# GpSimd adds two of three key tiles of a head's exponentials ahead of TensorE's softmax sums

### What does this kernel compute?

```python
q = q * cos + _rotate_half(q) * sin
k = k * cos + _rotate_half(k) * sin
k = jnp.repeat(k, rep, axis=1)
v = jnp.repeat(v, rep, axis=1)
scores = jnp.einsum('bhqd,bhkd->bhqk', q, k) * scaling
attn = jax.nn.softmax(scores, axis=-1)
out = jnp.einsum('bhqk,bhkd->bhqd', attn, v)
```

### What was edited?

For every head GpSimd adds key tiles 0 and 1 of the exponentials into a 128x384 buffer. TensorE's sums then take two steps per group: step 0 on key tile 2, step 1 on the added pair. A group has five steps instead of six; slot 1 of a group loses its second one. The added pairs lie in memory that is free for part of an iteration (parts of xT, r1 and qlo), so GpSimd first waits for the readers of those, and the writers wait for the sums. The semaphore of the stacked heads is split, so that GpSimd need not wait for the stacked maxima.

```diff
@@ attention_phase @@
-        VALUE_STEPS = {0: (0, 1), 1: (2, 3), 2: (4,), 3: (5,)}
+        VALUE_STEPS = {0: (0, 1), 1: (2,), 2: (3,), 3: (4,)}
+        SUM_STEPS = 2
-        STACK = 16 * (2 * 6 + P // HD)
+        STACK = 16 * 2 * 6
+        MAX_STACK = 16 * (P // HD)
+        PAIR_SUM = [[part(arena, (14336 + 1536 * (g % 2) if last else (15872, 6144, 7680, 10752)[g]), [REP, SEQ])
+                     for g in range(NKV)] for last in range(2)]
@@ def values(G, q) @@
+                if q == 1:
+                    pe.wait_ge(pair_added, REP * (G + 1))
+                if q == SUM_STEPS:
                     pe.wait_ge(v_copied, NT * (b + 1))
                     wait(pe, o_ready, G)
                 for j in range(REP):
-                    w = ones[:, :] if sums else vv[:, b % 3, kt, HD * g:HD * (g + 1)]
-                    m = T.matmul(ps[HD * j:HD * (j + 1), 3 + sums, 0:SEQ], w, PT[:, (REP * G + j) % RING, kt, :],
-                                 start=(kt == 0), stop=(kt == NT - 1))
+                    bank = ps[HD * j:HD * (j + 1), 3 + sums, 0:SEQ]
+                    if q == 0:
+                        m = T.matmul(bank, ones[:, :], PT[:, (REP * G + j) % RING, NT - 1, :], start=True, stop=False)
+                    elif q == 1:
+                        m = T.matmul(bank, ones[:, :], PAIR_SUM[b == B - 1][g][:, j, :], start=False, stop=True)
+                    else:
+                        m = T.matmul(bank, vv[:, b % 3, kt, HD * g:HD * (g + 1)], PT[:, (REP * G + j) % RING, kt, :],
+                                     start=(kt == 0), stop=(kt == NT - 1))
@@ ScalarE, before xT is written @@
+                        wait(act, sums_done, NKV * (b - 1) + 3)
@@ VectorE, rope and q_lo @@
+                if s == 0:
+                    wait(dve, sums_done, NKV * (a - 1))
...
+                if i == 0 and a >= 1:
+                    dve.wait_ge(sums_done, NKV * (a - 1) + 1)
@@ GpSimd @@
+            def add_pair_of_tiles(b, n):
+                g, N = n // REP, NH * b + n
+                if n % REP == 0:
+                    if g == 0 or b == B - 1:
+                        pool.wait_ge(stacked[1], STACK * (b + 1))
+                    if b == B - 1:
+                        wait(pool, sums_done, NKV * b + g - 1 if g >= 2 else 0)
+                    elif g in (1, 2):
+                        pool.wait_ge(q_ready, NT * (b + 2))
+                        pool.wait_ge(kv_ready, NT * (b + 2))
+                    elif g == 3:
+                        pool.wait_ge(heads_turned, NTILE * (b + 2))
+                pool.wait_ge(probs_ready, N + 1)
+                G.tensor_tensor(PAIR_SUM[b == B - 1][g][:, n % REP, :], PT[:, N % RING, 0, :], PT[:, N % RING, 1, :],
+                                ALU.add).then_inc(pair_added, 1)
...
+                    if main and n != 0:
+                        add_pair_of_tiles(b, n)
                     if prev2 and n == 7:
                         places(d)
                     if prev2 and n == 0:
                         inverse_deviation2(d)
+                    if main and n == 0:
+                        add_pair_of_tiles(b, n)
```

More of the change, by code:

```diff
@@ L628, in attention_phase @@
         stacked = [sem(f"stacked{i}") for i in range(2)]
+        max_stacked = [sem(f"max_stacked{i}") for i in range(2)]
+        pair_added = sem("pair_added")
         raw_scores, max_ready = sem("raw_scores"), sem("max_ready")
@@ L737, in stack_max @@
                     sp.dma_start(QT[SPLIT:QR, heads, :].rearrange("p h (s j q) -> p h s j q", s=NT, q=HD)[:, :, :, j, :]
-                                 .bitcast(F32), mrow[HD * j:HD * j + NH // 2, half, :, :]).then_inc(stacked[half], 16)
+                                 .bitcast(F32), mrow[HD * j:HD * j + NH // 2, half, :, :]).then_inc(max_stacked[half], 16)
             def load_shared_weights():
@@ L743, in load_shared_weights @@
                     sp.wait_ge(done, count * B)
+                sp.wait_ge(sums_done, NKV * (B - 1))
                 for g, w in enumerate((sw_gate, sw_up)):
@@ L858, in scores @@
                     pe.wait_ge(stacked[2 * h // NH], STACK * (b + 1))
+                    pe.wait_ge(max_stacked[2 * h // NH], MAX_STACK * (b + 1))
                 wait(pe, probs_ready, NH * b + h)
@@ L869, in values @@
                 b, g = G // NKV, G % NKV
-                kt, sums = q % NT, 1 - q // NT
+                sums = int(q < SUM_STEPS)
+                kt = q - SUM_STEPS
                 if q == 0:
@@ L874, in values @@
                     wait(pe, max_ready, 0 if G else UNITS)
-                if q == NT:
+                if q == 1:
+                    pe.wait_ge(pair_added, REP * (G + 1))
+                if q == SUM_STEPS:
                     pe.wait_ge(v_copied, NT * (b + 1))
@@ L878, in values @@
                 for j in range(REP):
-                    w = ones[:, :] if sums else vv[:, b % 3, kt, HD * g:HD * (g + 1)]
-                    m = T.matmul(ps[HD * j:HD * (j + 1), 3 + sums, 0:SEQ], w, PT[:, (REP * G + j) % RING, kt, :],
-                                 start=(kt == 0), stop=(kt == NT - 1))
-                if q == NT - 1:
+                    bank = ps[HD * j:HD * (j + 1), 3 + sums, 0:SEQ]
[6 more added lines that the diff above has]
+                                     start=(kt == 0), stop=(kt == NT - 1))
+                if q == 1:
                     m.then_inc(sums_done, 1)
-                if q == 2 * NT - 1:
+                if q == SUM_STEPS + NT - 1:
                     m.then_inc(pv_done, 1)
@@ L1054, in _ @@
                         project_out(c, OUT_SECOND[n])
-            for q in range(2 * NT):
+            for q in range(SUM_STEPS + NT):
                 values(NKV * B - 1, q)
@@ L1338, in max_row @@
                 if a >= 1:
-                    dve.wait_ge(stacked[half], STACK * a)
+                    dve.wait_ge(max_stacked[half], MAX_STACK * a)
                 V.transpose(mrow[:, half].rearrange("p s h -> p (s h)"), maxes[:, half].rearrange("p s h -> p (s h)"))\
```

### Where does the old version spend its time?

How to read it: one execution, slowest core, us unless ns; L and a number is a source line. 1 busy time by engine, 2 the same in 40 slices (tenths; PEclk the granted TensorE clock), 3 DMA queues, 4 the chain that set the end, 5 groups by cost and what they waited for, 6 DMA issues and landing times. The chain is left out here.

```text
span 1481.2 us, 23472 instructions
## 1 busy us (share of the span) xinstructions
PE 1279.1 (86%) x9192; PEld 825.2 (56%) x9192; DVE 757.2 (51%) x1667; ACT 420.4 (28%) x695; POOL 501.5 (34%) x453
## 2 busy tenths in 40 slices
PE   5196678889898989999887879999998999989995
PEld 5196434445445454646444768666665666656662
DVE  6984466657686877776764352222222322222321
ACT  2121314444444353535354421111111111111110
POOL 0000101111213434342466375333443444434434
PEclk9598769999999999999999989999999999999998
DMA  3024141312515151523270484799999999999983
GB/s 112 0 61 99 26 97 41 84 41 62 129 43 134 38 139 31 150 41 107 64 228 30 127 293 60 220 311 296 305 330 287 314 329 324 297 279 308 320 278 41
DMA packets 139829, 239.82 MB, mean 162 GB/s; under 512 B 61112, under 2 KB 81224, under 8 KB 139720
## 3 DMA queue, kind: packets, MB, share of 16 engines
q1 hardware_dynamic: 115880, 214.10, 45.5%
q0 software_dynamic: 23840, 24.23, 9.1%
HBM read 175.59 MB, written 38.90 MB: 145 GB/s over the span
## 5 line engine op out<-in xcount | busy, mean ns | idle before, releaser
L1969 POOL DMA_INDIRECT out_rows<-mo_y,mo_scatter_half x128 | 182.5, 1426 | 246.3 <-DMA out_rows<-mo_y,mo_scatter_half 160.2
L1332 DVE TENSOR_REDUCE at_maxes<-at_ps 128x1 f32<-128x384 f32 x384 | 195.3, 552 | 63.2 <-PE at_ps L894 56.2
L1100 ACT ACTIVATE bulk<-at_ps 128x1152 f32<-128x1152 f32 x128 | 144.6, 1129 | 272.5 <-PE at_ps L861 260.9
L1592 POOL DMA_INDIRECT slot_table<-at_toki,at_si x144 | 145.3, 1009 | 106.4 <-DVE at_maxes L1332 75.9
L70 PE MATMUL mo_ps<-arena_view,arena_view 128*117 128x384 f32 (+1 forms) x864 | 168.8, 344 | 1.1 <-PEq L549 1.1
L70 PEld LDWEIGHTS mo_ps<-arena_view,arena_view 128*117 128x117 f32 (+1 forms) x864 | 146.5, 179 | 14.6 <-issue 14.5
L894 PE MATMUL at_ps<-late_view,late_view 128*128 128x384 bf16 x384 | 117.0, 354 | 38.6 <-DVE at_maxes L1332 18.8
L852 PE MATMUL at_ps<-arena_view,arena_view 128*128 128x512 f32 (+1 forms) x576 | 115.1, 351 | 3.8 <-ACT arena_view L1185 2.3
L894 PEld LDWEIGHTS at_ps<-late_view,late_view 128*128 128x128 bf16 x384 | 31.3, 98 | 147.9 <-DVE at_maxes L1332 107.5
L852 PEld LDWEIGHTS at_ps<-arena_view,arena_view 128*128 128x128 f32 x576 | 90.4, 193 | 36.7 <-issue 22.3
L861 PE MATMUL at_ps<-arena_view 97*128 97x384 f32 x384 | 97.7, 364 | 6.8 <-DMA arena_view<-at_mrow 5.1
(11 more groups left out here) (218 smaller groups left out, 1827.9 us busy)
## 6 DMA issues: line engine op xcount, KB each, us to landing
bulk<-in_L_ffn_w_gate SPq DMA_DIRECT2D x32, 704.0 KB
bulk<-in_L_ffn_w_up SPq DMA_DIRECT2D x32, 704.0 KB
late_view<-in_L_ffn_w_gate SPq DMA_DIRECT2D x32, 704.0 KB
late_view<-in_L_ffn_w_up SPq DMA_DIRECT2D x32, 704.0 KB
arena_view<-arena_view SPq DMA_DIRECT2D x96, 192.0 KB
late_view<-in_L_ffn_w_down SPq DMA_DIRECT2D x32, 512.0 KB
bulk<-in_L_ffn_w_down SPq DMA_DIRECT2D x32, 512.0 KB
out_rows<-at_hr SPq DMA_DIRECT2D x8, 768.0 KB, 3.8
```

The costliest lines, as they stand in the source:

```text
L1100: A.activation(PT[:, N % RING, :, :], ps[:, 0:NT, 0:SEQ], ACT.Exp, scale=float(HD) ** -0.5)\
L1332: V.tensor_reduce(maxes[:, half, s, h:h + 1], ps[:, raw_bank(a, u), 0:SEQ], AX.X, ALU.max, negate=True)\
L1592: G.indirect_dma_start(slot_table, bass.IndirectOffsetOnAxis(ap=si[:, e % 2, m:m + 1], axis=0), toki[:, e % 2, m // TOPK:m // TOPK + 1], N ...
L1969: G.indirect_dma_start(acc_halves, bass.IndirectOffsetOnAxis(ap=scatter_half[:, half, 2 * p + e:2 * p + e + 1], axis=0), y[:, p % 2, e, co ...
```

### How long did it take before?

| what | value |
|---|---|
| time, median of 3 runs | 1471.44 us (1464.85 to 1482.06) |
| the profiled execution | 1482.99 us, span 1481.2 us |
| TensorE matmul busy | 1279.1 us, 86% |
| VectorE busy | 757.2 us, 51% |
| GpSimd busy | 501.5 us, 34% |
| granted TensorE clock, whole span | 0.939 |
| attention, 229 to 812 us: TensorE / VectorE / ScalarE / GpSimd busy | 519.92 / 407.54 / 258.37 / 198.21 us |
| line 880, sums / values matmuls | 768 records each, 87.1 / 83.2 us busy |
| line 1332, row maxima on VectorE | 384 of 552 ns |

### Faster or slower?

Change in run time: +1.1%.

| kernel | median | runs |
|---|---|---|
| before, on the same chips | 1474.11 us (1464.85 to 1482.06) | 10 |
| changed | 1489.01 us (1482.22 to 1498.89) | 10 |

The ratio is 1.0106, with a 95% interval of 1.0065 to 1.0146: about 1% slower, where 1% faster was forecast. The profiled execution of the changed kernel has a span of 1491.7 us; the medians are 14.9 us apart, the two profiled spans 10.5 us, as the profiled execution of before lies further above its median (8.9 us) than that of the changed kernel (4.5 us).

A forecast was written before the change was run, and what follows sets the result against it. TensorE was taken to pace attention, though not every slot: the routing chain through VectorE bounds slots 1 and 5 in five iterations. 19 us gained minus 5 us for adds gave 14 us, so 1457 us, range 1440 to 1475 us.

The forecast's parts named there:

- the steps taken out pay in the slots of the row maxima: Slots 9 and 13: VectorE idles 0.96 us for TensorE after slot 13's step, so two 0.85 us steps per iteration come off fully.
- the steps ahead of the routing mask pay nothing: Slots 1 and 5: steps removed, 0.83 us each, mostly only lengthen TensorE's 1.56 us wait for the routing mask.
- The three iterations without the full routing chain: First two route nothing, last prepares no next sequence: each should keep all four removed steps of 0.85 us.
- The gross gain: Attention stage: 5 x 2 + 3 x 4 = 22 steps of 0.85 us removed from TensorE, a gain of 19 us.
- VectorE shows no contention beside GpSimd: VectorE beside the 128 GpSimd adds: line 1316 takes 0.41 us with GpSimd at work and 0.41 us without.
- the wait for the adds costs 5 us: Step 1 waits for the last pair: 0.5 us in slot 4 of 8 iterations, 1 us at the end.
- strongest way to the other side: Adds behind rope sums and scatters: TensorE waits 1.5 us in 32 groups, 49 us, giving 1493 us; slower by over 1%: 0.09.
- TensorE keeps its clock: TensorE throughout attention: removed steps were priced at 0.85 us or 0.83 us each, with no term for a clock change.

### Why was the prediction wrong?

The main cause of the measured 1.0106: the adds that GpSimd took over lengthen attention by 26.5 us, while the sum steps taken off TensorE shorten it by 16.0 us. With the two steps kept and the adds left out, which leaves one key tile in three out of the softmax sums, attention took 584.9 us; it took 600.9 us before the change and 611.4 us with the change. The adds do harm in two ways: they stand in GpSimd's fixed order between TensorE and what it waits for, and they hold up VectorE's instructions that read SBUF alone. The forecast had 14 us of gain, from 19 us for the steps and 5 us for the adds.

**That the steps taken out pay in the slots of the row maxima.** It was forecast that two steps per iteration come off there in full, 1.7 us, since VectorE waits for TensorE. Right on the whole, though not iteration by iteration: without the adds slots 8 to 15 became 15.3 us shorter in all eight iterations, against 8 x 1.7 = 13.6 us. In iterations 1 to 6 it was 0.7 to 2.9 us each, in the last 3.7 us, and in the first they became 1.3 us longer. VectorE's wait behind the step of slot 13 fell from 0.96 to 0.19 us with the change.

**That the steps ahead of the routing mask pay nothing.** Right: they only lengthened the wait at the mask, from 0.87 to 2.25 us in iteration 5. Without the adds slots 0 to 7 of iterations 2 to 5 stayed at 40.5 to 41.3 us, against 40.4 to 41.5 us before. The three iterations without the full routing chain were overrated: in the first two, slots 0 to 7 became only 0.8 and 1.3 us shorter, in the last one not at all. Taken whole, these three gained 5.1 us, where 12 steps of 0.85 us, 10 us, were forecast, and the other five 10.9 us, where it was 8.5 us. The gross gain, forecast at 19 us, was 16.0 us: close, by two errors that partly cancel.

**That VectorE shows no contention beside GpSimd.** This is a step that failed: contention was put at nothing, and it was read from the wrong instruction. The forecast took a rope instruction, 0.41 us with GpSimd at work and 0.41 us without. Its inputs are a PSUM bank and one SBUF table, and after the change all 48 of this shape still take 0.41 to 0.42 us, beside an add or not. The instructions on the way to the mask read SBUF alone. The one-hot build, two SBUF inputs, took 1.67 us before and 3.69 us beside the adds; with the adds moved behind it, 1.49 us. The scaling of the gate scores, SBUF to SBUF, took 1.94 us before and 2.74 us in the changed kernel; with the adds moved beside it, it took 3.54 us, and with the adds moved behind that as well, 1.94 us again. The trace of before held the sign: its scaling took 1.94 us where the rope sum ran beside it, and 0.74 us in the last iteration, where none does:

```profile
622.09 1.94 DVE L1405 TENSOR_SCALAR late_view<-late_view,at_rsum 128x64 f32<-128x64 f32 x3
622.11 1.54 POOL L1564 TENSOR_TENSOR arena_view<-arena_view,arena_view 128x640 f32<-128x640 f32 x1 [3.04 <-DVE arena_view L1317]
...
771.80 0.74 DVE L1405 TENSOR_SCALAR late_view<-late_view,at_rsum 128x64 f32<-128x64 f32 x3
```

The Trainium skill states the rule, in "SBUF — State Buffer", section "Who interferes with whom": a VectorE instruction with two SBUF inputs contends with a GpSimd instruction that reads SBUF, one with at most one SBUF input outside the 2-port modes does not, and `tensor_scalar` can enter such a mode. The traces agree with that rule in all three cases: 1.67 to 3.69 us, 0.41 to 0.41 us, 1.94 to 3.54 us.

**That the wait for the adds costs 5 us.** This is the other step that failed. The term was mis-sized, 5 us where the adds cost 26.5 us, and looked for in the wrong slot. Half an add, 0.5 us, was put on slot 4 of each iteration, and 1 us on the end. The wait for an add in slot 4 passed 0.3 us in three iterations only, 0.75, 0.64 and, in the last, 2.96 us, and the one at the end was 2.38 us. Three other waits had no term:

- In the last iteration GpSimd has three scatters in each of slots 2 to 7, 0.97 us each with 0.30 us ahead of the next. With an add behind each three, TensorE stood 10.26 us at the second sum step, in slot 8. With three steps and no adds in this iteration alone, it took 58.6 us in place of 69.0 us, and the ratio to before went from 1.0106 to 1.0021. With the adds left in and the 18 scatters moved behind attention's loop, it took 55.1 us, but the routing behind the loop then waited for the scatters, and the whole kernel took 1.0139 of before. The forecast had this mechanism as its strongest way to the other side, but as adds behind scatters in every group and 1.5 us each; it was in the main one group and 10 us.
- The rope sum, which TensorE needs for the head turns, stood behind two adds and the output part in the iteration after the first: it began at 309.04 us where VectorE was done at 306.23 us. With the adds of heads 4 and 5 behind it, these slots took 33.9 us in place of 36.75 us.
- The mask, through the contention above: the wait of TensorE's matmuls at it was 0.87 us before, 2.25 us with the steps out and no adds, and 3.92 us with the adds, in iteration 5.

**That TensorE keeps its clock.** The forecast took TensorE's durations at the clock of before; this term it put at nothing. Behind the wait of 3.92 us, scores that took 0.77 us at the same place before took 1.31 us. The granted clock of the 26 us around it was 0.80, against 0.87 before; that is 3.6 us more at 1.2 GHz. A delay of 2 us in the mask went with 3.5 us more by the end of slot 7 in that iteration. Over attention the granted clock was 0.96 before, 0.94 without adds and 0.92 with the change, so a part of the fall came with the steps and not with the adds. With the adds kept off VectorE's SBUF work the stretch was at 0.87 again, yet slots 0 to 7 took 42.4 us there, against 41.05 us before. The runs did not take the clock apart from the waits, so that the clock follows the waits, and how much of the 3.5 us is clock, is argued, not shown.

With the change undone in the last iteration, and the adds of the others kept clear of the rope sum and of VectorE's SBUF instructions, it is faster than the kernel before: 0.991 (0.9877 to 0.9944). That this is near the forecast's 1457 us of 1471 us (0.990) does not bear the forecast out: it is another placement of the adds, with seven iterations changed in place of eight.

What stays open: without the adds, slots 8 to 15 of iterations 0 to 6 took 5.2 us more in all than with them, so the adds' cost of 26.5 us is a balance of 20.0 us in slots 0 to 7, 11.6 us in slots 8 to 15 of the last iteration, and that 5.2 us given back. Why was not tried. All sizes inside attention come from one execution of each kernel, in which the same code differed by up to 2 us in the last iteration; the ratios of the whole kernel, 1.0106 with adds and 0.993 without, are what many runs show.

### What carries over to other kernels?

Work moved to an idle engine is priced by three questions, not by its busy share: what stands ahead of it in that engine's order in the tightest stretch (here one iteration of eight made 10 us of the loss), what of that engine's own work now stands behind it, and which instructions of the neighbour run beside it. To judge contention between GpSimd and VectorE from a trace, compare an instruction of the same operands with and without the neighbour at work: one that reads PSUM says nothing of one that reads SBUF alone. An added instruction can be worth holding back: GpSimd's last group of adds stood idle 1.21 us for VectorE here, and slots 0 to 7 of four iterations became 1.1 to 2.6 us shorter.

### What did the runs show of the hardware?

- Three VectorE instructions of 128x384 with two SBUF inputs took 1.48 to 1.49 us in iterations 2 to 5 where the adds were moved behind them, and 3.38 to 3.91 us in the changed kernel with GpSimd adds beside them; GpSimd's went from 1.01 to 1.31 us at the same time. Both sides pay.
- Small instructions pay as much: a 128x3 `tensor_scalar` in SBUF (line 1443 of the changed kernel), 0.17 us the other seven times it runs, stood at 3.55 us beside three adds that took 2.96 us:

```profile
795.40 3.55 DVE L1443 TENSOR_SCALAR at_tokf<-at_tokf 128x3 f32<-128x3 f32 x1
...
795.95 2.96 POOL L1600 TENSOR_TENSOR arena_view<-bulk 128x384 f32<-128x384 f32 x3
```

- A scatter costs GpSimd 1.28 us from start to start (0.97 us and 0.30 us ahead of the next), more than an add of 128x384 (1.01 us), so 18 of them fill 23 us.
